# GNN kernel, last stage: part of the sum moves to TensorE and PSUM, one row of each step to VectorE

**Trace summary.** One profiled execution on the slowest core, in us unless ns is written; L12 is line 12 of the kernel. 1 busy time (PEld: TensorE's weight loads), 2 busy tenths in 40 slices (PEclk: granted clock), 3 DMA queues, 4 the chain that ended last, 5 costly groups with the idle time before them and its releaser, 6 DMA issues.

```text
span 1866.3 us, 26601 instructions
## 1 busy us (share of the span) xinstructions
PE 1288.2 (69%) x7942; PEld 987.5 (53%) x7942; DVE 1254.8 (67%) x4534; ACT 846.0 (45%) x1831; POOL 1352.6 (72%) x1216
## 2 busy tenths in 40 slices
PE   4777766565556555489898998898898989882000
PEld 3454434344344433367777777777776777771000
DVE  6887864344334433468877777777877778777995
ACT  1121112122111211146665656565666656564999
POOL 7777756777777777777787877878787877854442
PEclk9877877877777877789999999999999999996555
DMA  8999977977776787456656666666666666654885
GB/s 244 303 287 281 287 182 182 241 180 191 178 190 178 179 185 187 112 136 160 151 144 148 146 153 140 152 150 152 153 143 149 145 147 150 160 129 120 276 276 186
DMA packets 323282, 338.47 MB, mean 181 GB/s; under 512 B 159851, under 2 KB 279237, under 8 KB 323141
## 3 DMA queue, kind: packets, MB, share of 16 engines
q1 hardware_dynamic: 257285, 249.61, 45.1%
q0 software_dynamic: 65856, 87.18, 25.3%
HBM read 209.30 MB, written 146.56 MB: 191 GB/s over the span
## 4 chain that ended last, share of the span: by engine, by line
POOL 24%; ACT 9%; issue 9%; DMA 7%; PE 5%; DVE 4%; SPq 1%; ACTq 0%; POOLq 0%; DVEq 0%
POOL arena L527 14%; POOL sum_table L602 10%; ACT arena L747 7%; DMA arena<-node_table 4%; PE bank L1179 3%; DMA arena<-node_table,dst_t 2%; PE bank L1144 1%; DVE arena L953 1%; DVE arena L878 1%; ACT L697 1%; PE bank L1161 1%; PE bank L1140 0%; DVE arena L906 0%; DVE arena L901 0%; ACT arena L694 0%
## 5 line engine op out<-in xcount | busy, mean ns | idle before, releaser
L527 POOL DMA_INDIRECT arena<-m_table,ptr x392 | 379.1, 967 | 132.0 <-issue 116.4
L602 POOL DMA_INDIRECT sum_table<-arena,put_sum x196 | 317.2, 1619 | 77.4 <-issue 56.4
L527 POOL DMA_INDIRECT arena<-node_table,dst_t x196 | 205.7, 1050 | 64.6 <-issue 60.2
L574 POOL DMA_INDIRECT node_table<-arena x196 | 192.4, 982 | 73.1 <-issue 57.0
L845 DVE TENSOR_TENSOR arena<-bank,arena 96x512 f32<-96x512 f32 x49 | 33.6, 687 | 295.8 <-ACT arena L640 295.8
L527 POOL DMA_INDIRECT kept_x<-x,arena x196 | 186.8, 953 | 59.6 <-issue 59.6
L659 ACT ACTIVATE arena<-bank 96x512 f32<-96x512 f32 (+1 forms) x294 | 151.5, 532 | 148.4 <-PE bank L1144 146.0
L1098 PE MATMUL bank<-ident,arena 128*96 128x128 f32 x392 | 78.5, 365 | 197.8 <-DMA arena<-m_table,ptr 197.7
L1144 PEld LDWEIGHTS bank<-ident,arena 128*96 128x96 f32 x1176 | 153.8, 175 | 108.3 <-issue 63.4
L640 ACT ACTIVATE arena<-bank 96x512 f32<-96x512 f32 x49 | 29.1, 594 | 395.9 <-PE bank L1098 395.9
L1098 PEld LDWEIGHTS bank<-ident,arena 128*96 128x96 f32 x392 | 65.4, 225 | 238.9 <-DMA arena<-m_table,ptr 235.5
(11 more groups left out here) (139 smaller groups left out, 3098.4 us busy)
## 6 DMA issues: line engine op xcount, KB each, us to landing
arena<-node_table SPq DMA_DIRECT2D x98, 576.0 KB, 5.7
node_table<-arena SPq DMA_DIRECT2D x49, 768.0 KB
sum_table<-arena SPq DMA_DIRECT2D x51, 400.0 KB
arena<-sum_table SPq DMA_DIRECT2D x48, 400.0 KB, 3.7
arena<-x_columns SPq DMA_DIRECT2D x98, 192.0 KB
node_table<-x SPq DMA_DIRECT2D x48, 384.0 KB, 5.9
out<-arena SPq DMA_DIRECT2D x46, 384.0 KB, 3.3
arena<-src_line SPq DMA_DIRECT2D x98, 128.0 KB, 3.7
```

The lines of the kernel that those rows point to most:

```text
L527: return pool.indirect_dma_start(out=into, out_offset=None, in_=table, in_offset=bass.IndirectOffsetOnAxis(ap=idx, axis=0)).then_inc(done, 16)
L574: pool.indirect_dma_start(out=node_table, in_=m12[:, b % 3, j, :], in_offset=None, out_offset=bass.IndirectOffsetOnAxis(ap=put_agg[:, t:t ...
L602: pool.indirect_dma_start(out=sum_table, in_=sums[:, b % 3, j, :], in_offset=None, out_offset=bass.IndirectOffsetOnAxis(ap=put_sum[:, t:t ...
```

**Timings so far.**

| what | value |
|---|---|
| median of 3 runs | 1862.32 us (1859.39 to 1869.14) |
| profiled execution: its own time / span | 1868.05 us / 1866.3 us |
| busy share of the span, PE / DVE / ACT / POOL | 69% / 67% / 45% / 72% |
| last stage, 1700 to 1867 us: share of the chain on the normalizing activation (L747) | 70.1% of the chain from 1690 us |
| the load of sums in the last stage (L506) | two of 400.0 KB a step, 3.7 us median from issue to landing |
| ScalarE copy of 128x384 in other stages, from SBUF (L652) / from PSUM (L706) | 519 ns / 479 ns |

**Reference program.**

```python
# layer 0: c1, c2 = two edge convolutions with a leaky relu
x = _layernorm(x + c2)                      # x1
# layer 1, _L1_gnn_ref(x, qW, kW, vW, src, dst): rows = src, cols = dst
exp_s = jnp.exp(scores)
norms = jax.ops.segment_sum(exp_s, rows, num_segments=nvar)[rows]
w = exp_s / (norms + 1e-08)
res = jax.ops.segment_sum(w[:, :, None] * v, rows, num_segments=nvar).reshape(nvar, d)
return embeds + res                         # embeds = x1
# and around it
x = _layernorm(x + _L1_gnn_ref(x, ...))
```

**Patch.** In the last stage TensorE forms 2 x1 + res for the odd units in PSUM, with a matmul of a doubled identity and `kept_x` and one of the identity and the sums, both 384 columns wide; a step has two such pairs. VectorE keeps the addition for the even units. `bn_stats` and ScalarE's activations read the second half of each step's rows from PSUM. VectorE normalizes row 0 of each step, ScalarE the rest. `last_out` has four places in place of two. The load into a place now waits for TensorE's addition too.

```diff
--- before.py
+++ after.py
@@ -194,8 +194,9 @@
 
         carve = carver(arena, ARENA)
         last_sums = carve(2, ALONG, DV)
-        last_pre = carve(4, ALONG, D)
-        last_out = carve(2, ALONG, D)
+        last_pre = carve(4, 2 * TG, D)
+        last_out = carve(4, ALONG, D)
+        twice = carve(P)
         inv_den = carve(2, ALONG * HEADS)
         last_moments = carve(2, 2 * ALONG, 6)
         last_apart = carve(2 * ALONG)
@@ -209,6 +210,13 @@
         def last_rows(g):
 
             return ALONG if g > 0 else ALONG // 2
+
+        def last_row(g, r):
+
+            half = last_rows(g) // 2
+            if r < half:
+                return last_pre[:, g % 4, r, :]
+            return bank[g % 4 * 2 + (r - half) // TG][:, (r - half) % TG * D:((r - half) % TG + 1) * D]
 
         def last_of(q):
 
@@ -357,7 +365,10 @@
 
 
         f_in = ring("f_in")
-        f_stored = ring("f_stored")
+        f_stored = ring("f_stored", 4)
+        f_twice_made = sem("f_twice_made")
+        f_added = sem("f_added")
+        f_vector_out_made = sem("f_vector_out_made")
         f_inv_made = sem("f_inv_made")
         f_res_made = sem("f_res_made")
         f_pre_made = sem("f_pre_made")
@@ -502,24 +513,27 @@
             for g in range(LAST + 5 + 1):
                 if g <= LAST:
                     wait(sp, f_pre_made, g - 1)
+                    wait(sp, f_added, g - 1)
                     for w, (v, many) in enumerate(last_views(sum_table, g, DV)):
                         sp.dma_start(last_sums[:, g % 2, w * many * TG:(w + 1) * many * TG, :].rearrange("p (v r) d -> p v r d", r=TG),
                                      v).then_inc(f_in[g % 2], 16)
                 b = g - 5
                 if b >= 0:
                     wait(sp, f_out_made, b + 1)
-                    rows = last_out[:, b % 2]
+                    wait(sp, f_vector_out_made, b + 1)
+                    rows = last_out[:, b % 4]
                     if b < LAST:
                         for w, (v, many) in enumerate(last_views(out, b, D)):
                             sp.dma_start(v, rows[:, w * many * TG:(w + 1) * many * TG, :].rearrange("p (v r) d -> p v r d", r=TG)
-                                         ).then_inc(f_stored[b % 2], 16)
+                                         ).then_inc(f_stored[b % 4], 16)
                     else:
                         for r, n in ((0, UNITS - 4), (2, UNITS - 3), (1, UNITS - 2)):
-                            sp.dma_start(unit_rows(out, n), rows[:, r * TG:(r + 1) * TG, :]).then_inc(f_stored[b % 2], 16)
+                            sp.dma_start(unit_rows(out, n), rows[:, r * TG:(r + 1) * TG, :]).then_inc(f_stored[b % 4], 16)
                         sp.dma_start(out[(UNITS - 1) * GE:N, :].rearrange("(p r) d -> p r d", r=TG),
-                                     rows[0:TAIL, 3 * TG:4 * TG, :]).then_inc(f_stored[b % 2], 16)
-            wait(sp, f_stored[0], 32 * (LAST // 2) + 64)
-            wait(sp, f_stored[1], 32 * (LAST // 2))
+                                     rows[0:TAIL, 3 * TG:4 * TG, :]).then_inc(f_stored[b % 4], 16)
+            for u in range(4):
+                stores = len(range(u, LAST, 4)) * 2 + (4 if u == LAST % 4 else 0)
+                wait(sp, f_stored[u], 16 * stores)
 
         @block.gpsimd
         def _(pool):
@@ -740,11 +754,11 @@
             for g in range(LAST + 1):
                 q, at = (g + 1) // 2, (g + 1) % 2 * ALONG
                 wait(act, f_shift_made, q + 1)
-                wait(act, *turn(f_stored, g - 2, 32))
-                for r in range(last_rows(g)):
+                wait(act, *turn(f_stored, g - 4, 32))
+                for r in range(1, last_rows(g)):
                     if r == last_rows(g) // 2 and g % 2 == 0 and g < LAST:
                         last_std_of(q + 1)
-                    made = nc.scalar.activation(last_out[:, g % 2, r, :], last_pre[:, g % 4, r, :], ACT.Identity,
+                    made = nc.scalar.activation(last_out[:, g % 4, r, :], last_row(g, r), ACT.Identity,
                                                 scale=last_rstd[:, q % 2, at + r:at + r + 1],
                                                 bias=last_shift[:, q % 2, at + r:at + r + 1])
                 made.then_inc(f_out_made, 1)
@@ -1000,6 +1014,7 @@
 
             wait_all(dve, e_put, PUT)
             dve.wait_ge(l_x1_made, G + 1)
+            nc.vector.tensor_scalar(twice[:], ident[:], 2.0, None, ALU.mult).then_inc(f_twice_made, 1)
             for g in range(LAST + 2):
                 u, b = g % 2, g - 1
                 q, pair_done = (b + 1) // 2, b >= 0 and b % 2 == 0
@@ -1012,7 +1027,10 @@
                                          last_sums[:, u, 0:n, D:DV]).then_inc(f_inv_made, 1)
                 if b >= 0:
                     dve.wait_ge(f_pre_made, b + 1)
-                    measured = measure(last_pre[:, b % 4], last_moments[:, v], (b + 1) % 2 * ALONG, last_rows(b))
+                    for r in range(last_rows(b)):
+                        if r == last_rows(b) // 2:
+                            dve.wait_ge(f_added, b + 1)
+                        measured = nc.vector.bn_stats(last_moments[:, v, (b + 1) % 2 * ALONG + r, :], last_row(b, r))
                 if pair_done:
                     measured.then_inc(f_measured, 1)
                     wait(dve, f_shift_made, q - 1)
@@ -1024,11 +1042,9 @@
                     at = first // 2 * TG
                     wait(dve, f_res_made, g + 1)
                     wait(dve, f_out_made, g - 3)
-                    for w, kept in ((0, kept_c), (1, kept_x)):
-                        made = nc.vector.scalar_tensor_tensor(
-                            last_pre[:, g % 4, w * many * TG:(w + 1) * many * TG, :], kept[:, at:at + many * TG, :], 2.0,
-                            last_sums[:, u, w * many * TG:(w + 1) * many * TG, 0:D], ALU.mult, ALU.add)
-                    made.then_inc(f_pre_made, 1)
+                    nc.vector.scalar_tensor_tensor(
+                        last_pre[:, g % 4, 0:many * TG, :], kept_c[:, at:at + many * TG, :], 2.0,
+                        last_sums[:, u, 0:many * TG, 0:D], ALU.mult, ALU.add).then_inc(f_pre_made, 1)
                 if pair_done:
                     wait(dve, f_std_made, q + 1)
                     wait(dve, f_out_made, 2 * q - 3)
@@ -1036,6 +1052,12 @@
                     dve.wait_ge(f_rstd_made, q + 1)
                     nc.vector.scalar_tensor_tensor(last_shift[:, v, of], last_mean2[:, v, of], -0.5, last_rstd[:, v, of],
                                                    ALU.mult, ALU.mult).then_inc(f_shift_made, 1)
+                    dve.wait_ge(f_shift_made, q + 1)
+                    for done in range(max(b - 1, 0), b + 1):
+                        wait(dve, *turn(f_stored, done - 4, 32))
+                        at = (done + 1) % 2 * ALONG
+                        nc.vector.tensor_scalar(last_out[:, done % 4, 0, :], last_row(done, 0), last_rstd[:, v, at:at + 1],
+                                                last_shift[:, v, at:at + 1], ALU.mult, ALU.add).then_inc(f_vector_out_made, 1)
 
         @block.tensor
         def _(pe):
@@ -1211,6 +1233,20 @@
                     second(k_ends[s])
 
 
+            pe.wait_ge(l_x1_made, G + 1)
+            pe.wait_ge(f_twice_made, 1)
+            for g in range(LAST + 1):
+                first, many = (4 * g - 2, 2) if g > 0 else (0, 1)
+                wait(pe, f_out_made, g - 3)
+                wait(pe, f_res_made, g + 1)
+                for i in range(many):
+                    n, at = first // 2 + i, (many + i) * TG
+                    into = bank[g % 4 * 2 + i][:, 0:TG * D].rearrange("p (r d) -> p r d", d=D)
+                    nc.tensor.matmul(into, twice[:], kept_x[:, n * TG:(n + 1) * TG, :], start=True, stop=False)
+                    added = nc.tensor.matmul(into, ident[:], last_sums[:, g % 2, at:at + TG, 0:D], start=False, stop=True)
+                added.then_inc(f_added, 1)
+
+
 def kernel(x, src, dst, edge_attr_32, L0_gnn_W1_msg, L0_gnn_W1_edge, L0_gnn_W1_root, L0_gnn_b1,
            L0_gnn_W2_msg, L0_gnn_W2_edge, L0_gnn_W2_root, L0_gnn_b2, L1_gnn_qW, L1_gnn_kW, L1_gnn_vW):
     import numpy as np
```

**Estimate beforehand.** The prediction took ScalarE to bound the last stage at about 11.5 us a pair, then the sums' loop, 10.2 to 11.9 us, about 11: 0.5 us x 12 pairs = 6 us gained, 1856 us, range 1847 to 1868.

**Effect.** Change in run time: +1.1%.

The changed kernel takes 1887.43 us, median of 4 runs (1876.88 to 1890.99), against 1864.32 us for the kernel before beside it: ratio 1.0114, 95% interval 1.0070 to 1.0157. It is slower, by about 1.1%.

A forecast was written before the change was run, and what follows sets the result against it.

The forecast's parts named there:

- ScalarE bounds the stage before, and loses 0.7 us a pair of steps, or a little more: Last stage: ScalarE, busy 30.00 of 30 us, gives up 2 of 32 rows a pair, 0.70 us; PSUM reads up to 0.6 more.
- VectorE's round falls to about 10.5 us: Last stage: VectorE loses 2 x 0.9 us of additions a pair, gains about 0.7 us; its round falls from 11.5 us.
- 10.8 were forecast "if TensorE keeps up": Last stage: 10.8 us expected for a pair of steps, provided TensorE's additions do not hold it up.
- VectorE would then be the limit: Last stage: if PSUM reads save ScalarE up to 0.6 us more a pair, VectorE limits, its round about 10.5 us.
- The addition takes 2.0 to 3.6 us a step: Last stage, TensorE: four matmuls a step, each 0.49 us at the higher clock or 0.89 us at the lower.
- The clock will be in the middle, and so will the addition: Last stage: clock stood at 0.74 where TensorE was busy 55%, so the middle was expected, about 11 us a pair.
- The loop of the sums' place: Last stage: reciprocal and GpSimd 3.4 us, TensorE 2.0 to 3.6, load 4.6 to 4.9; 10.2 to 11.9 us a pair.
- The other side: clock at 0.50, loop of 12 us or more, VectorE stalling, 1870 us: Last stage: strongest way to a slower result, VectorE stalling on PSUM rows; a slower outcome was given chance 0.12.

**Why the prediction was wrong.**

The main cause of the measured outcome: the addition on TensorE takes 5.2 us in every second step through most of the stage, because the engine's clock falls from 1.00 to 0.50 while it idles for more than 4 us before it, and this addition lies on the loop that sets the pace of the last stage. That loop belongs to one of the two places in SBUF that the loaded sums use in turn: reciprocal and multiply 3.4 us, addition 5.2 us, and about 5 us until the next sums are in the same place. It comes to 13.6 us a pair of steps, where the kernel before took 11.5 us, bound by ScalarE. With six idle matmuls a step, which held the clock at 1.00, the same change took 1864.57 us in place of 1887.43 us, which is the time of the kernel before (1864.12 us).

That the length of the addition is what counts is shown a second way: with half of it left out, mostly at the half clock and 2.9 us long, the kernel took 1858.93 us.

The prediction said 1856 us, range 1847 to 1868. Point by point:

- *ScalarE bounds the stage before, and loses 0.7 us a pair of steps, or a little more.* Right. Its rows' busy time fell from 141.9 to 130.2 us over the stage, and the tail, where little but ScalarE runs, shortened by 3.3 us.
- *VectorE's round falls to about 10.5 us.* Not reached: it waited for loads or for TensorE. With the clock held and a third place for the sums the pair took 10.9 us (10.8 were forecast "if TensorE keeps up") and the kernel 1850.61 us against 1862.51 us, so the gain that was forecast is there once TensorE and the loads are out of the way. That VectorE would then be the limit is not borne out: in that run ScalarE was busy 96.34 of 100 us and VectorE 90.54.
- *The addition takes 2.0 to 3.6 us a step.* This is the step that failed. It was made by multiplying the length of one matmul record of an earlier stage, 0.49 or 0.89 us, by four calls. But the trace holds two overlapping records for each such 32-bit call: 294 records of that line stand for the 147 calls that its loops make. Measured were 2.8 us at the full clock and 5.2 us at half. At the full clock the calls of 384 columns start 0.64 us apart, at half 1.28 us apart. The Trainium skill, "FP8 and Floating Point Precision", TensorE Precision Notes, says that true FP32 takes four passes through the array; an estimate by it, 4 x 384 columns at one a clock of 2.4 GHz, is 0.64 us, and the distance in the trace agrees, though the trace shows two records a call and not four.
- *The clock will be in the middle, and so will the addition.* This step failed too. The mean was forecast as about 0.74 and was 0.75, but the clock is not in between: from 1761 us on one addition runs at 0.50 and the next at 1.00. TensorE is idle for more than 4 us before the first kind (4.7 to 4.8 us in the middle of the stage) and for less than 1 us before the second. The loop runs over the first alone, so it pays 5.2 us and not the mean of 4.0 us. With the right price of a call and the mean of 4.0 us the sum would have been 12.0 to 12.3 us a pair, already above the 11.5 us of before; the alternation adds 1.2 us. The Trainium skill, "TensorE: Matmul & The Clock Gate", HAM oscillation, describes a loop in which TensorE waits for data in every round and so starts each round cold, that is at the half clock; the trace agrees for the steps behind the long wait, every second one, while those behind the short wait start at 1.00.
- *The loop of the sums' place.* The mechanism was right: a place is held through reciprocal, multiply, addition and the next load, summed as 3.4 + addition + 4.6 to 4.9 us. With 5.2 us in it, the same sum gives 13.2 to 13.5 us, against 13.6 us in the trace. So one mis-sized term, on the loop that was named, turned a gain into a loss. An estimate from it, 12 pairs x (13.4 - 11.5) = 23 us, equals the 23 us between the medians partly by luck: in the two profiled executions the stage grew by 17.8 us, since its first rounds were shorter and its end too.
- *The other side: clock at 0.50, loop of 12 us or more, VectorE stalling, 1870 us.* The long loop came, 13.6 us, and was worse than forecast for the same reason. The rest came otherwise: the clock was 0.50 in the additions on the loop alone, 0.75 in the mean, and VectorE waited for loads (25.3 us between 1730 and 1850 us) far more than for the PSUM rows (6.3 us).

Of the rivals: VectorE's new row is not the cause, since with it undone the kernel still took 1881.02 us. The two places alone are not either: a third place without the clock brought it to 1876.56 us only, since VectorE then waits 24.9 us for the PSUM rows of the same slow addition.

What stays open: in the one trace of the kernel before, the last stage begins at 1701.2 us, and in the six others at 1690.7 to 1699.1 us. Whether this is the spread of executions or something that the change does to the stages ahead was not tried. A load of sums took 4.5 us to land (median) in place of 3.7 us, and landing is part of the loop; how much of the loss that is, and why, was not separated. The effect of the four places for results by themselves was not tried either; the only wait for a store that any trace of the stage shows is 0.9 us in all, in the run with three places for results and the clock held.

**What to carry to other kernels.**

Before work is moved to an idle engine, ask how long the engine will have idled when each piece arrives: a mean clock hides that the piece on the critical loop may be the one that runs at half the clock. Price a call by the distance between its start and that of the next call, and count how many records one call leaves, in place of taking the mean length of one record. And when a buffer gets a second reader, add that reader's time to the loop load, use, free, load before anything is credited for the engine relieved.

**What was not expected of the hardware.**

- ScalarE's 96-wide activation is shorter from PSUM than from SBUF: 446 ns against 493 ns a piece, and 0.335 us against 0.377 us of busy time. Before the change, all from SBUF, it was 462 ns and 0.362 us. VectorE's `bn_stats` shows little difference: 249 ns from PSUM, 238 ns from SBUF.
- Doing more on TensorE made it quicker where it mattered: six more short matmuls a step (12 records, 1.6 us) cut the slow addition from 5.2 to 2.8 us.
- The loads of sums took longer to land, 4.5 us median against 3.7 us in the last stage, though less was moved per microsecond (234 against 281 GB/s between 1730 and 1830 us). Stores took 5.3 us against 3.3 us. The cause was not looked for.
